# Macaron block on eight cores: x added to the turned sums in their PSUM banks, and head 0's key and query projected by token halves

### What does this kernel compute?

```python
# x: (8, 512, 128) float32, one sequence for each core
x = x + 0.5 * ffn(layernorm(x), Wg, Wu, Wd)      # sum over 8 experts of (silu(x@Wg) * (x@Wu)) @ Wd, F = 512
x = x + attn(layernorm(x), ...)                  # 16 heads, d = 64
x = x + 0.5 * ffn(layernorm(x), Wg, Wu, Wd)
# attn: Q = X Wq + bq, K = X Wk + bk (2 x 64 columns each head), V = X Wv + bv
#   P = softmax(Q1 K1^T / 8) - lam * softmax(Q2 K2^T / 8);  O = P V;  Y = Ocat Wo + bo
#   result = 0.2 * (layernorm(Y) * gamma + beta)
```

### What was edited?

In the first feed-forward the copy to `turn_T` scales by 0.5, a matmul of the identity with x opens the bank, and the turned sums are added to it by matmuls. Statistics and z are taken from the bank, and ScalarE copies x out of it to `x_b`. The turned z goes to a bank of its own, `psA[0]`. Head 0's key and query are projected, cast and split by halves of 256 tokens, each half in a bank of its own; head 1's as before. The idle turns of TensorE go from (22, 3, 7) to (11, 3, 2). The bodies of `turn_back` and `transpose_half` stay otherwise as they were.

```diff
...
     psR = [rows.rearrange("p (j e) -> p j e", e=E) for rows in (psM[:, HS:S], psB[:, 0:HS])]
+    psZ = [psH, [psA[0][:, half, 0:HS] for half in range(HALVES)], psH]
+    psX = [bank.rearrange("p (j e) -> p j e", e=E) for bank in psH]
     tiles = [slice(half * HALF, (half + 1) * HALF) for half in range(HALVES)]
...
     DOWN = 4
-    IDLE_TURNS = [(26, 4, 4), (22, 3, 7)]
+    IDLE_TURNS = [(26, 4, 4), (11, 3, 2)]
     END_TURNS = (4, 3)
...
-    FIRST = [("k", 0), ("q", 0), ("k", 1), ("q", 1)]
-    FIRST_BANK = [psB, psO[:], psA[1][:, 0], psM[:]]
+    FIRST = [("k0", 0), ("q0", 0), ("k0", 1), ("q0", 1), ("k", 1), ("q", 1)]
+    FIRST_BANK = {("k0", 0): psB[:, cols[0]], ("k0", 1): psD[:, cols[1]], ("q0", 0): psA[1][:, 0, cols[0]], ("q0", 1): psA[1][:, 1, cols[1]],
+                  ("k", 1): psO[:], ("q", 1): psM[:]}
+    LOW_LATER = 1
     HV = H // 2
...
     def bank_m(use):
         return psD if use == BESIDE else psO[:] if use[0] == "v" else psM[:]
+    def head_of(use):
+        kind, k = use
+        return (kind[0], k, slice(0, S)) if kind in "kq" else (kind[0], 0, cols[k])
     def before_m(use):
...
             if norm[0:2] == ("z", 1):
-                dve.wait_ge(x_done, norm[2] + 1)
+                dve.wait_ge(dT_back, norm[2] + 1)
             if norm[0:2] == ("z", 0):
...
         def low_z(n, half):
             dve.wait_ge(z_hi_done, HALVES * n + half + 1)
-            nc.vector.tensor_tensor(z_lo[:, cols[half]], psH[half], f32(z_hi[:, cols[half]]), ALU.subtract).then_inc(z_lo_done, 1)
+            nc.vector.tensor_tensor(z_lo[:, cols[half]], psZ[n][half], f32(z_hi[:, cols[half]]), ALU.subtract).then_inc(z_lo_done, 1)
         def low_first(k):
...
             nc.vector.tensor_tensor(h_lo[g % NH][:, at], hid[:, g % 2, at], f32(h_hi[g % NH][:, at]), ALU.subtract).then_inc(h_lo_done, 1)
-        def back_to_x(f, x_from, x_to):
+        def output_rows():
             for half in range(HALVES):
                 at = tiles[half]
-                dve.wait_ge(dT_back, HALVES * f + half + 1)
-                nc.vector.scalar_tensor_tensor(x_to[:, at], psH[half].rearrange("p (j e) -> p j e", e=E), FFN_SCALE, x_from[:, at],
-                                               ALU.mult, ALU.add).then_inc(x_done, 1)
+                dve.wait_ge(dT_back, HALVES + half + 1)
+                nc.vector.scalar_tensor_tensor(x_b[:, at], psX[half], FFN_SCALE, x_a[:, at], ALU.mult, ALU.add).then_inc(x_done, 1)
+        def in_bank(j):
+            half, n = divmod(j, HALF)
+            return psX[half][:, n]
         def second_feed_forward():
...
                     low_h(NC + n - 1)
-            back_to_x(1, x_a, x_b)
-        def feed_forward(f, x_from, x_to):
+        def first_feed_forward():
...
-            back_to_x(f, x_from, x_to)
         def low_m(use, psM_=psM[:]):
-            kind, k = use
+            kind, k, at = head_of(use)
             dve.wait_ge(m_hi, M_HEADS.index(use) + 1)
             hi, lo, bias = (q_hi, q_lo, bq_s) if kind == "q" else (k_hi, k_lo, bk_s)
-            nc.vector.scalar_tensor_tensor(lo[:, k % KB], psM_, bias[:, k:k + 1], f32(hi[:, k % KB]), ALU.add, ALU.subtract).then_inc(m_read, 1)
+            nc.vector.scalar_tensor_tensor(lo[:, k % KB, at], psM_, bias[:, k:k + 1], f32(hi[:, k % KB, at]), ALU.add, ALU.subtract).then_inc(m_read, 1)
         def copy_v(use):
...
         def attention():
...
                 low_z(1, half)
-            for use, bank in zip(FIRST[:-1], FIRST_BANK):
-                low_m(use, bank)
+            for use in FIRST[:-LOW_LATER]:
+                low_m(use, FIRST_BANK[use])
             for i in range(SLOTS):
...
                 if i == 0:
-                    low_m(FIRST[-1], FIRST_BANK[-1])
+                    for use in FIRST[-LOW_LATER:]:
+                        low_m(use, FIRST_BANK[use])
                 if (past := slot_due(i, MIX)) is not None:
...
             low_last_o(0)
+            dve.wait_ge(x_done, HALVES)
             nc.vector.scalar_tensor_tensor(x_a[:], beta_b[:].to_broadcast([P, J, E]), ATTN_SCALE, x_b[:],
...
             dve.wait_ge(residual_done, 1)
-        def first_norms(n, x):
-            for half in range(HALVES):
-                norm_stats(("z", n, half), lambda j: x[:, j])
-            for half in range(HALVES):
-                norm_z(("z", n, half), lambda j: x[:, j])
         for half in range(HALVES):
...
         low_first(1)
-        feed_forward(0, x_a, x_b)
-        first_norms(1, x_b)
+        first_feed_forward()
+        for half in range(HALVES):
+            norm_stats(("z", 1, half), in_bank)
+        for half in range(HALVES):
+            norm_z(("z", 1, half), in_bank)
         attention()
...
         def high_z(n, half):
             act.wait_ge(zT_done, HALVES * n + half + 1)
-            nc.scalar.activation(z_hi[:, cols[half]], psH[half], ACT.Copy).then_inc(z_hi_done, 1)
+            nc.scalar.activation(z_hi[:, cols[half]], psZ[n][half], ACT.Copy).then_inc(z_hi_done, 1)
         def gates(g):
...
             nc.scalar.activation(h_hi[g % NH][:, at], hid[:, g % 2, at], ACT.Copy).then_inc(h_hi_done, 1)
-        def turn_copies():
+        def turn_copies(scale):
             for half in range(HALVES):
-                nc.scalar.activation(turn_T[:, cols[half]], psD[:, cols[half]], ACT.Copy).then_inc(dT_copied, 1)
+                nc.scalar.activation(turn_T[:, cols[half]], psD[:, cols[half]], ACT.Copy, scale=scale).then_inc(dT_copied, 1)
+        def keep_rows(half):
+            act.wait_ge(z_done, J + (half + 1) * HALF)
+            nc.scalar.activation(x_b[:, tiles[half]], psX[half], ACT.Copy).then_inc(x_done, 1)
         def second_feed_forward():
...
             act.wait_ge(d_done, 2 * NC + HEAD)
-            turn_copies()
+            turn_copies(1.0)
         def feed_forward(f):
...
             act.wait_ge(d_done, NC * (f + 1))
-            turn_copies()
+            turn_copies(FFN_SCALE)
             if f == 0:
...
         def high_m(use, psM_=psM[:]):
-            kind, k = use
+            kind, k, at = head_of(use)
             act.wait_ge(*filled(use))
...
             hi, bias = (q_hi, bq_s) if kind == "q" else (k_hi, bk_s)
-            nc.scalar.activation(hi[:, k % KB], psM_, ACT.Identity, bias=bias[:, k:k + 1]).then_inc(m_hi, 1)
+            nc.scalar.activation(hi[:, k % KB, at], psM_, ACT.Identity, bias=bias[:, k:k + 1]).then_inc(m_hi, 1)
         def copy_v(use):
...
         def attention():
             act.wait_ge(bias_done, 7)
-            for use, bank in zip(FIRST, FIRST_BANK):
-                high_m(use, bank)
+            for use in FIRST:
+                high_m(use, FIRST_BANK[use])
             for i in range(SLOTS):
...
         for half in range(HALVES):
+            keep_rows(half)
             high_z(1, half)
...
                 pe.wait_ge(z_done, J * n + half * HALF + j + 1)
-                last = nc.tensor.matmul(psH[half][:, j * P:(j + 1) * P], z[:, half * HALF + j], ident[:], start=True, stop=True,
+                last = nc.tensor.matmul(psZ[n][half][:, j * P:(j + 1) * P], z[:, half * HALF + j], ident[:], start=True, stop=True,
                                         is_transpose=True)
...
             for half in range(HALVES):
-                pe.wait_ge(dT_copied, HALVES * f + half + 1)
-                turn_back(half).then_inc(dT_back, 1)
+                add_back(half)
+        def add_back(half):
+            nc.tensor.matmul(psH[half], ident[:], x_a[:, tiles[half]].rearrange("p j e -> p (j e)"), start=True, stop=False, skip_group_check=True)
+            pe.wait_ge(dT_copied, half + 1)
+            for j in range(HALF):
+                at = half * HS + j * P
+                last = nc.tensor.matmul(psH[half][:, j * P:(j + 1) * P], turn_T[:, at:at + P], ident[:], start=False, stop=True, skip_group_check=True)
+            last.then_inc(dT_back, 1)
         def turn_back(half):
...
             else:
+                kind, k, rows = head_of(use)
                 at = slice(0, P) if kind == "q" else slice(P, 2 * P)
-                last = three_pass(nc, psM_, wqk_hi[:, k, at], wqk_lo[:, k, at], z_hi[:], z_lo[:], True, True, low_ready)
+                last = three_pass(nc, psM_, wqk_hi[:, k, at], wqk_lo[:, k, at], z_hi[:, rows], z_lo[:, rows], True, True, low_ready)
             last.then_inc(m_filled, 1)
         def score(i):
...
             at, n = slice(qt * P, (qt + 1) * P), h % KB
-            if qt == 0:
+            if h == 0 and qt % HALF == 0:
+                pe.wait_ge(m_hi, max(M_HEADS.index(("k0", 1)), M_HEADS.index(("q0", qt // HALF))) + 1)
+            elif qt == 0:
                 pe.wait_ge(m_hi, max(M_HEADS.index(("k", h)), M_HEADS.index(("q", h))) + 1)
             if i == 1:
-                pe.wait_ge(*read(FIRST[2]))
+                pe.wait_ge(*read(("q0", 1)))
             wait(pe, exp_done, 2 * (i - 1))
             for step, (q, k) in enumerate(((q_hi, k_hi), (q_hi, k_lo), (q_lo, k_hi))):
```

(32 more changed lines are left out.)

### What did one profiled run look like?

How to read it: one execution, slowest core, us unless ns; L and a number is a source line. 1 busy time by engine, 2 the same in 40 slices (tenths; PEclk the granted TensorE clock), 3 DMA queues, 4 the chain that set the end, 5 groups by cost and what they waited for, 6 DMA issues and landing times.

```text
span 330.7 us, 5743 instructions; the slowest of 8 cores (318.6 to 330.7 us)
## 1 busy us (share of the span) xinstructions
PE 318.8 (96%) x1916; PEld 227.9 (69%) x1916; DVE 255.4 (77%) x490; ACT 259.1 (78%) x575; POOL 215.8 (65%) x207
## 2 busy tenths in 40 slices
PE   7999999999989999999999999999999999999995
PEld 7788788888856766556555555556547788888884
DVE  4865677778578998989899999988886766666663
ACT  3867777776468999899999999998985477777762
POOL 2535665576319799899999898988991445555510
PEclk9988888888888888888889999999999999999999
DMA  5676645423000003000030000000000003333000
GB/s 156 183 208 141 174 108 133 113 77 96 2 0 1 3 0 97 1 2 0 2 94 5 0 2 0 4 0 2 0 2 1 3 0 97 95 95 97 2 0 32
DMA packets 21534, 16.76 MB, mean 51 GB/s; under 512 B 3289, under 2 KB 17410, under 8 KB 21506
## 3 DMA queue, kind: packets, MB, share of 16 engines
q1 hardware_dynamic: 21506, 16.41, 18.0%
HBM read 16.14 MB, written 0.26 MB: 50 GB/s over the span
## 4 chain that ended last, share of the span: by engine, by line
PE 75%; ACT 11%; DVE 8%; DMA 2%; issue 2%; POOL 1%; SPq 1%; DVEq 0%; ACTq 0%; POOLq 0%
PE psA L1028 13%; PE psA L35 9%; PE psA L36 9%; PE psA L39 9%; PE psO L1062 6%; ACT e L837 6%; PE psT L35 5%; PE psT L39 5%; PE psT L36 5%; PE psM L35 3%; DVE neg_max L642 3%; PE psT L1050 3%; DMA raw_g<-in_L_ffn_Wg_dram 2%; PE psM L39 2%; PE psM L36 2%
## 5 line engine op out<-in xcount | busy, mean ns | idle before, releaser
L837 ACT ACTIVATE e<-psA,neg_max 128x512 f32<-128x512 f32 x128 | 87.9, 705 | 3.3 <-DVE neg_max L642 3.1
L642 DVE TENSOR_REDUCE neg_max<-psA 128x1 f32<-128x512 f32 x128 | 81.9, 681 | 7.3 <-PE psA L1028 6.8
L574 DVE TENSOR_TENSOR e<-psA,e 128x512 f32<-128x512 f32 (+1 forms) x68 | 44.9, 660 | 43.5 <-PE psA L39 20.9
L775 ACT ACTIVATE e<-psA 128x512 f32<-128x512 f32 (+1 forms) x68 | 39.0, 573 | 30.5 <-PE psA L39 28.8
L481 POOL TENSOR_TENSOR e<-e 128x512 f32<-128x512 f32 x40 | 52.9, 1323 | 5.4
L475 POOL TENSOR_SCALAR e<-e,recips 128x512 f32<-128x512 f32 x40 | 35.2, 881 | 17.2 <-DVE recips L646 17.2
L453 POOL TENSOR_TENSOR wd_lo<-raw_d,wd_hi 128x512 fp32r<-128x512 f32 x15 | 19.9, 1324 | 37.8 <-ACT wd_hi L759 37.8
L477 POOL TENSOR_SCALAR e<-e,recips,minus_lam 128x512 f32<-128x512 f32 x55 | 44.2, 806 | 0.2 <-DVE recips L646 0.2
L844 ACT ACTIVATE room<-psT 128x512 f32<-128x512 f32 x61 | 37.7, 618 | 4.1 <-PE psT L1050 4.1
L1028 PEld LDWEIGHTS psA<-k_hi,q_hi 64*128 64x128 f32 x128 | 12.7, 194 | 39.5 <-ACT e L837 25.1
L1028 PE MATMUL psA<-k_hi,q_hi 64*128 64x512 f32 x128 | 33.7, 522 | 2.4 <-ACT e L837 2.1
(11 more groups left out here) (204 smaller groups left out, 745.5 us busy)
## 6 DMA issues: line engine op xcount, KB each, us to landing
raw_g<-in_L_ffn_Wg_dram SPq DMA_DIRECT2D x16, 256.0 KB, 2.9
raw_u<-in_L_ffn_Wu_dram SPq DMA_DIRECT2D x16, 256.0 KB, 3.3
raw_d<-in_L_ffn_Wd_dram SPq DMA_DIRECT2D x16, 256.0 KB, 4.9
room<-in_L_attn_Wq_dram SPq DMA_DIRECT2D x4, 256.0 KB, 7.1
room<-in_L_attn_Wk_dram SPq DMA_DIRECT2D x4, 256.0 KB, 7.3
room<-in_L_attn_Wv_dram SPq DMA_DIRECT2D x2, 256.0 KB, 5.5
room<-in_L_attn_Wo_dram SPq DMA_DIRECT2D x2, 256.0 KB, 5.6
x_a<-in_L_attn_X_dram SPq DMA_DIRECT2D x2, 128.0 KB, 2.6
```

Of the source, the lines that this page charges most:

```text
L574: nc.vector.tensor_tensor(hid[:, g % 2, at], psU[g % 2][:, at], gate[:, g % 2, at], ALU.mult).then_inc(hid_done, 1)
L642: nc.vector.tensor_reduce(neg_max[:, i % E1, n:n + 1], psA[i % 2][:, n], axis=AX_X, op=ALU.max, negate=True).then_inc(max_done, 1)
L775: nc.scalar.activation(gate[:, g % 2, at], psG[g % 2][:, at], ACT.Silu).then_inc(gate_done, 1)
L837: nc.scalar.activation(e, psA[i % 2][:, n], ACT.Exp, bias=neg_max[:, i % E1, n:n + 1], accum_out=sums[:, i % E1, n:n + 1]).then_inc(exp_do ...
```

### What were the times without the change?

| | |
|---|---|
| median of 3 runs | 333.49 us (333.28 to 333.73) |
| profiled execution, its own time | 332.45 us |
| span of the slowest core in it (core 1) | 330.7 us |
| TensorE matmul, busy | 318.8 us (96%) |
| VectorE busy | 255.4 us (77%) |
| ScalarE busy | 259.1 us (78%) |
| GpSimd busy | 215.8 us (65%) |
| granted TensorE clock, mean, core 1 | 0.908 |

### Did it help?

New time over old: 0.9979, so close to no change.

The changed kernel took 332.87 us (median of 17 runs), the kernel before 333.57 us in the same comparison. The ratio is 0.9979, with a 95% interval from 0.9972 to 0.9987: 0.7 us faster (0.4 to 0.9). Ratios, and the means of spans further down, leave out the executions in which the granted clock of some cores fell and the time rose by some per cent, as the one of the changed kernel that took 348.41 us.

What follows compares the result with a forecast made beforehand. No engine is full in the bridge; a chain through TensorE, VectorE, GpSimd and ScalarE bounds it. Gains of 0.4 (x part) and 0.5 us (halves) sum to 0.9 of 333.5, giving 332.6 us, between 331.6 and 333.7.

Steps and rivals of the forecast that it cites:

- That the bridge carries the gain to the end: From the first maximum of the scores VectorE is busy in nine tenths of nearly every slice; the bridge's gain should reach the end.
- The halved projections: Head 0's projections: six 256-column passes, 0.7 us, run before z's second half, ahead of the old start; 0.5 us gained.
- the 0.2 us put aside: Behind head 0's projections: casts and differences become six instead of four, most in waits, so 0.5 of 0.7 us counts.
- The rival, that the small casts hold the second key back: Head 0's projections: extra small casts delay the second key, only 0.4 us stays, nothing measurable; chance of the same time 0.31.
- x added in the bank: Bridge's start: statistics read the bank, saving VectorE's two passes adding x, 0.67 us; about 0.25 given back; gains about 0.4 us.
- ScalarE's copy of x out of the bank: In the bridge: copying x out falls to ScalarE in an idle stretch; no cost was counted.
- The price of the full matmuls: Turned sums in the bridge: full matmuls take 0.7 us where transposes took 0.49, so about 0.25 us is given back.
- to about when VectorE gets there: Second half's x matmul in the bridge delays only its own half, to about VectorE's arrival; the first half's fits a wait.
- The other way, a fall of the clock: Attention: fewer idle turns lower TensorE's granted clock, or slots interleave worse; ends at about 334.8 us; chance of slower 0.12.

### Why was the prediction right, with one term mis-sized?

The forecast was 332.6 us, 0.9 us faster; 332.87 was measured, 0.7 us faster (0.4 to 0.9). The range, 331.6 to 333.7 us, held the measured time, but it would have held no gain at all too, so the steps say more than the range.

The bridge from the feed-forward to attention begins where ScalarE starts to copy the feed-forward's sums, and ends at the first maximum of the scores. Times under 11 us are counted from that copy; those between 80 and 100 us are of core 1's span. The compared executions had a granted clock of 0.81 in the bridge. Further runs had 1.0 throughout, called full clock here; the kernel before took 321.5 to 321.7 us there.

**The main cause.** TensorE begins head 0's projections while ScalarE still casts the second half of z. The first projection stood at 6.00 us before and at 5.29 after, and the first maximum of the scores at 10.46 and 9.77. Attention took 148.2 and 148.1 us from its first maximum to its last. At full clock the halved projections alone, with their two idle turns, brought the first maximum 0.46 us forward and the x part alone 0.28; together they gave 0.75 there. (The x part: x and the turned sums are added by matmuls in PSUM, and statistics and z read there.)

**That the bridge carries the gain to the end: right for the whole change.** The bridge became 0.69 us shorter and the median 0.70 us. At full clock it was 0.75 us for the bridge, and the cores' spans became 0.78 us shorter on average. The reason given, VectorE busy in nine tenths of nearly every slice behind the bridge, reads the page too high: of its 18 slices from 99 to 248 us ten stand at nine tenths and eight at eight. For the parts alone the step is less sure: with the halves alone the spans became 0.40 us shorter on average for 0.46, with the x part alone 0.11 for 0.28, with a standard error of 0.06 and 0.08.

**The halved projections, forecast 0.5 us: right in kind, near in size.** They were to use the wait for the second half of z: six passes, 0.7 us, ahead of the old start. The first projection began 0.71 us ahead of it. From there to the first maximum were 4.46 us before and 4.48 after, so that the 0.2 us put aside for ScalarE's and VectorE's smaller and more numerous steps was not needed at clock 0.81; at full clock these stretches were 3.92 and 4.02 us, and 0.10 of it was. The rival, that the small casts hold the second key back until this part gives nothing, did not come true. With the two idle turns set back to the old seven, which fill the same wait, the first maximum came 0.52 us later at full clock and this part's gain was gone.

The part was worth 0.46 us at full clock. In the clock of the measured comparison no run had it alone; there it is what is left of 0.69 us behind z, which itself came only 0.06 sooner: 0.63 us. At full clock the seven turns ended about as the cast of z did, and cutting them to five with nothing else changed gave 0.01 us. At the lower clock they lasted 0.2 us beyond the cast, so some of the 0.63 may be had by fewer turns alone; that wasn't run.

**x added in the bank, forecast 0.4 us: the term that was mis-sized.** At z's second high half 0.06 us was left at clock 0.81, and 0.30 at full clock. So at 0.81 the prediction put 0.34 us too much on this part and 0.13 too little on the other, and it is partly luck that its sum came nearer than this term did. ScalarE's copy of x out of the bank cost nothing, as forecast: from the end of the second half's z to its cast were 0.45 us before and after, though the copy now ends just ahead of the cast (90.12 and 0.38 long, against 90.54). Three steps were missed:

- The price of the full matmuls was taken from rows at another clock. The prediction let statistics begin 0.67 - 0.25 = 0.42 us sooner. They began 0.40 us sooner at full clock, but 0.34 at 0.81. The four records that it priced at 0.7 us ran at a granted clock of 1.00, and the same four in the bridge, at 0.81, took 0.82 us. The stretch of those rows with its clock, the rows, and the same operation in the bridge after:

```profile
245.00:250.00 5.00, 5.00 (x43) 3.70 (x43) 3.75 (x5) 2.80 (x5) 2.53 (x3) 1.00 0.00 0
L1087 PE MATMUL psM<-ident,turn_T x4: 275/275/377, 248.1 to 248.5; 128*128 128x128 f32 x4
L1017 PE MATMUL psM<-ident,turn_T x4: 308/308/421, 85.6 to 86.2; 128*128 128x128 f32 x4
```

- The second half is on the path. VectorE takes its statistics before it scales the first half, so a late second sum delays both. The prediction saw it come "to about when VectorE gets there". At full clock that held: the second statistics began 2.07 us behind the copy, and leaving out the matmul that puts x into the second half's bank changed neither that nor the first maximum (8.96 both). At clock 0.81 they began at 2.36: TensorE's last full matmul began its group at 86.83 and ran to 87.54, and the statistics began at 87.57, 0.25 us behind the start of the variance operation ahead of them, where they began 0.08 behind it at full clock. So about 0.17 us was a wait for the x matmul and the full matmuls. That it is this wait at the lower clock is read from the rows; no run took it away there.

- Reading z's input from PSUM costs. One of the four z operations took 344 ns from `x_b` and 405 from the bank, and two in a row 0.60 and 0.72 us. The second half's two, which lie on the path, so give back 0.12 us; the prediction gave that no price. The tile of z, before and then after:

```profile
L539 DVE TENSOR_SCALAR z<-x_b,mv,rstd x4: 341/344/346, 87.8 to 89.0; 128x128 f32<-128x128 f32 x4
```

```profile
L548 DVE TENSOR_SCALAR z<-psM,mv,rstd x2: 403/405/407, 88.5 to 88.8; 128x128 f32<-128x128 f32 x2
L548 DVE TENSOR_SCALAR z<-psO,mv,rstd x2: 404/407/410, 89.4 to 89.7; 128x128 f32<-128x128 f32 x2
```

  The Trainium skill, VectorE: DVE Perf Modes, section "Why PSUM operands drop a tier", says that an fp32 operand in PSUM leaves such an operation at one element a cycle, where by the same page SBUF allows two; for 128 columns that is, by the page's clock of 0.96 GHz, an estimated 64 cycles or 67 ns. The trace agrees, with 61 ns.

At clock 0.81 these account for the term: 0.34 us at the first statistics, less 0.17 of wait and 0.12 of slower z, leaves 0.05, near the 0.06 measured.

**The other way, a fall of the clock: did not come.** The clock was 0.81 in the bridge, 0.90 in attention and 0.909 over the span, as before (0.908), and 1.0 throughout where the kernel before had 1.0, with 16 of TensorE's idle turns less.

### What carries over to other kernels?

Where a stage waits for one last piece, let the engine behind it begin on the half that is there, and take out whatever filler stands in that wait: here neither the halves (with seven turns) nor fewer idle turns (five for seven) gave anything at full clock without the other. Moving an addition into PSUM shortens the first consumer's wait, but then price every later read from the bank, and check the other half's arrival at each clock that the profile shows. Take each price from a stretch with the granted clock of the stage that it is for: the x part was worth 0.30 us at z's second half at full clock and 0.06 at 0.81.

### What did the runs show of the hardware?

- Two full fp32 matmuls of 128 columns took 0.82 us in the first half and 0.71 in the second, as four records each, and the two transposes of the same blocks 0.49 and 0.45, all at a granted clock of 0.81. At full clock it was 0.71 and 0.61 us against 0.44 and 0.44.
- The bridge is very regular: over the eight cores of one execution the first maximum stood within 0.03 us of one distance behind the copy, while the copy itself began 1.2 us apart in the whole change's execution at full clock (76.24 to 77.41 us). Differences of 0.05 us are seen in such a stage, while the interval of a comparison of times was 0.5 us wide or more.
